# Seven half products instead of eight in the first product of a macaron block

## The edit

It acts in tiles 1 to 15. Two blocks of 128 rows and 1024 columns of the hidden layer form a group, so a tile has four groups. In a group, rows and weights are cut into halves of the 512 inputs (row halves A11, A12, A21, A22; weight blocks B11 to B22), and the four outputs are made from seven half products of four matmuls each, by Strassen's scheme in Winograd's form, where eight were used. GpSimd forms the sums of row halves (S1 to S4) and, once, the sums of weight blocks (T1 to T4). ScalarE copies product 1 from one PSUM bank to another. VectorE copies product 5 from PSUM to SBUF, adds product 6's bank to it into a third PSUM bank, and later adds the bank with product 7 to it for the third output. Seven row halves are split into high and low parts and transposed, in three pieces, where four were. The normalised rows come from VectorE instead of ScalarE; the order of the steps, the statistics (now for two blocks at a time) and the places of the Gram and q work in the step order are changed with it. A third PSUM bank takes the place of one of the second product's; the ring of transposed hidden blocks has five places instead of six.

```diff
+        PIECE = ((0, 512, 0), (512, 512, 8), (1024, 768, 16))
+
+        def row_half(k):
+
+            return fv[:, HD * k:HD * (k + 1)]
+
+        def hl_part(i, h):
+            at, w, _ = PIECE[i]
+            return hl[:, 2 * at + h * w:2 * at + (h + 1) * w]
+
+        def xT_block(K, k, h, c):
+
+            i = min(k // 2, 2)
+            return xT[:, K % 2, PIECE[i][2] + h * PIECE[i][1] // P + 2 * (k - 2 * i) + c, :]
+
+        B11, B12, B21, B22 = range(4)
+        T1, T2, T3, T4 = 1, 4, 5, 6
+        A11, A12, S3, A22, S1, S2, S4 = range(7)
...
+            def sum_rows(K):
+
+                tt = nc.gpsimd.tensor_tensor
+                pool.wait_ge(ln_v["F"], SUB + 2 * K + 2)
+                pool.wait_ge(ln_lo["F"], SUB + 3 * K)
+                tt(row_half(S1), row_half(S3), row_half(A22), ALU.add).then_inc(x_summed, 1)
+                pool.wait_ge(x_summed, 4 * K + 1)
+                tt(row_half(S3), row_half(A11), row_half(S3), ALU.subtract).then_inc(x_summed, 1)
+                tt(row_half(S2), row_half(S1), row_half(A11), ALU.subtract).then_inc(x_summed, 1)
+                pool.wait_ge(x_summed, 4 * K + 3)
+                tt(row_half(S4), row_half(A12), row_half(S2), ALU.subtract).then_inc(x_summed, 1)
...
+            def make_blocks(q):
+
+                tt, w = nc.gpsimd.tensor_tensor, wf[:, q]
+                tt(w[:, T3], w[:, B22], w[:, B12], ALU.subtract, saturate=False).then_inc(blocks_made, 1)
+                pool.wait_ge(blocks_made, 3 * q + 1)
+                tt(w[:, T2], w[:, T3], w[:, B11], ALU.add, saturate=False).then_inc(blocks_made, 1)
+                pool.wait_ge(blocks_made, 3 * q + 2)
+                tt(w[:, T4], w[:, B21], w[:, T2], ALU.subtract, saturate=False).then_inc(blocks_made, 1)
...
+            def product(G, dst, rows, block, start, done):
+                for c in range(2):
+                    for h in range(2):
+                        last = nc.tensor.matmul(dst[:], xT_block(G // 2, rows, h, c), wf[:, G % 2, block, c, :],
+                                                start=start and c == 0 and h == 0, stop=False,
+                                                skip_group_check=True)
+                last.then_inc(done, 1)
+
+            def fc(n, s):
+
+                G, t = SUB * (n - 1) + s // 4, s % 4
+                M, N = H[G % 2], H[(G + 1) % 2]
+                if t == 0:
+                    if G < 2:
+                        pe.wait_ge(blocks_made, 7 + G)
+                    if G % 2 == 0:
+                        for i in range(3):
+                            pe.wait_ge(xT_landed[i], 16 * (G // 2 + 1))
+                    pe.wait_ge(gelu_done, STEPS - 1 if G == 0 else STEPS + 4 * (G - 1) + 1)
+                    product(G, M, A11, B11, True, p1_done)
+                    if G == 0:
+                        pe.wait_ge(tsum_saved, 1)
+                    else:
+                        pe.wait_ge(gelu_done, STEPS + 4 * (G - 1) + 2)
+                    product(G, HG, S1, T1, True, p5_done)
+                if t == 1:
+                    pe.wait_ge(p1_copied, G + 1)
+                    product(G, M, S2, T2, False, p6_done)
+                    product(G, N, A12, B21, False, p2_done)
+                if t == 2:
+                    pe.wait_ge(c12_seeded, G + 1)
+                    product(G, M, S3, T3, False, p7_done)
+                    product(G, HG, S4, B22, False, p3_done)
+                if t == 3:
+                    pe.wait_ge(c22_made, G + 1)
+                    product(G, M, A22, T4, False, p4_done)
...
-                if j == 0 and n > 0:
-                    pe.wait_ge(x_sub, u - 2)
+                first, last_q = (j == 0, j == 3) if n == 0 else (s % 8 in (0, 2), s % 8 in (5, 7))
+                if first and n > 0:
+                    pe.wait_ge(x_sub, u - 3 if u < 6 else u - 1)
...
+            def high_F(K, i):
+                at, w, _ = PIECE[i]
+                if i == 0:
+                    act.wait_ge(ln_v["F"], SUB + 2 * K + 1)
                 else:
-                    if kind == "A":
-                        act.wait_ge(ln_r["A"], 2 * (k + 1))
-                        act.wait_ge(gram_ready, DC * k)
-                        if s < 2:
-                            act.wait_ge(ln_lo["F"], SUB * (k + 2))
-                    else:
-                        wait_turned(act, qT_landed, k)
-                        wait(act, ln_lo["Q"], SUB * k)
-                    nb, r = nbA[:, SUB * t + s:SUB * t + s + 1], rA[:, SUB * t + s:SUB * t + s + 1]
-                if s >= 2 and (kind, k) != ("F", 0):
-                    act.wait_ge(ln_lo[kind], SUB * k + s - 1)
-                nc.scalar.activation(buf[:, s % 2, :], X[:, SUB * t + s, :], ACT.Identity, bias=nb, scale=r
-                                     ).then_inc(ln_v[kind], 1)
-
-            def ln_high(kind, k, s, dst):
-                buf = ub if kind == "Q" or (kind == "F" and k == 0 and s >= 2) else vb
-                act.wait_ge(ln_v[kind], SUB * k + s + 1)
-                nc.scalar.activation(dst[:, 0, s, 0:D], buf[:, s % 2, :], ACT.Copy).then_inc(ln_hi[kind], 1)
+                    act.wait_ge(x_summed, 4 * K + 2 * i)
+                wait(act, xT_landed[i], 16 * K)
+                nc.scalar.activation(hl_part(i, 0), fv[:, at:at + w], ACT.Copy).then_inc(ln_hi["F"], 1)
+
+            def copy_p1(G):
+                act.wait_ge(p1_done, G + 1)
+                nc.scalar.activation(H[(G + 1) % 2][:], H[G % 2][:], ACT.Copy).then_inc(p1_copied, 1)
...
+                    src = (H[(G + 1) % 2][:], HG[:], gf[:, Q % G_RING, :], H[G % 2][:])[e]
+                    act.wait_ge((p2_done, p3_done, c22_made, p4_done)[e], G + 1)
...
+                            square(p, at - 2)
+                            square(p, at - 1)
+                    if t == 1:
+                        gelu(n, s - 1)
+                        high(n, s - 1)
+                        square(n, s - 1)
+                    if t == 2:
+                        for q in (s - 1, s):
+                            gelu(n, q)
+                            high(n, q)
+                    if t == 3:
+                        gelu(n, s)
+                        high(n, s)
+                        square(n, s - 2)
+                    rows(n, s, with_gram, with_q, nxt)
...
+            def row_A(k, s):
+                at = SUB * k + s
+                if s < 2:
+                    dve.wait_ge(ln_lo["F"], SUB + 3 * (2 * k + 2))
+                    dve.wait_ge(ln_r["A"], 2 * (k + 1))
+                else:
+                    dve.wait_ge(ln_lo["A"], SUB * k + s - 1)
+                V.tensor_scalar(vb[:, s % 2, :], X[:, at, :], rA[:, at:at + 1], nbA[:, at:at + 1], ALU.mult, ALU.add
+                                ).then_inc(ln_v["A"], 1)
+
+            def row_F(K):
+
+                p, at = K % 2, SUB * ((K // 2 + 1) % NT) + 2 * (K % 2)
+                dve.wait_ge(ln_r["F"], 4 * (K + 2))
+                dve.wait_ge(ln_lo["F"], SUB + 3 * K)
+                wait(dve, ln_lo["A"], SUB * min(K // 2, NT))
+                for i in range(2):
+                    c = 2 * p + i
+                    V.tensor_scalar(vb[:, i, :], X[:, at + i, :], rf[:, c:c + 1], nbF[:, c:c + 1], ALU.mult, ALU.add
+                                    ).then_inc(ln_v["F"], 1)
+
+            def low_F(K, i):
+                at, w, _ = PIECE[i]
+                dve.wait_ge(ln_hi["F"], SUB + 3 * K + i + 1)
+                V.tensor_tensor(hl_part(i, 1), fv[:, at:at + w], hl_part(i, 0), ALU.subtract
+                                ).then_inc(ln_lo["F"], 1)
+
+            def save_p5(G):
+                dve.wait_ge(p5_done, G + 1)
+                wait(dve, c22_made, G)
+                V.tensor_copy(E5[:], HG[:]).then_inc(p5_saved, 1)
+
+            def seed_c12(G):
+
+                dve.wait_ge(p6_done, G + 1)
+                dve.wait_ge(p5_saved, G + 1)
+                V.tensor_tensor(HG[:], H[G % 2][:], E5[:], ALU.add).then_inc(c12_seeded, 1)
+
+            def make_c22(G):
+                Q = STEPS + 4 * G + 2
+                dve.wait_ge(p7_done, G + 1)
+                wait(dve, sq_done, Q - G_RING + 1)
+                V.tensor_tensor(gf[:, Q % G_RING, :], H[G % 2][:], E5[:], ALU.add).then_inc(c22_made, 1)
...
+            def next_rows(n, s, with_q):
+
+                K = 2 * n
+                if s == 6:
+                    stats_F(n, 0, with_q)
+                if s == 8:
+                    ln_var("F", K + 1)
+                if s == 9:
+                    scale_F(K + 1)
+                if s == 10:
+                    row_F(K)
+                if s == 11:
+                    stats_F(n, 1, with_q)
+                if s == 12:
+                    low_F(K, 0)
+                if s == 13:
+                    low_F(K, 1)
+                    low_F(K, 2)
+                if s == 14:
+                    ln_var("F", K + 2)
...
+                        save_p5(G)
+                    if t == 1:
```

(129 more changed lines are left out.)

381 lines of the change are left out of this document (204 added, 177 removed).

## What the kernel has to compute

```python
def ternarize_weights(w):
    gamma = jnp.mean(jnp.abs(w))
    return jnp.sign(jnp.round(w / (gamma + EPS))) * gamma

def bitlinear(x, w):
    xn = layer_norm(x)
    x_hat = xn + stop_gradient(absmax_quant(xn) - xn)
    w_hat = w + stop_gradient(ternarize_weights(w) - w)
    return einsum('bsd,od->bso', x_hat, w_hat)

def ffn(x, w_fc, w_proj):
    h = bitlinear(x, w_fc)              # 512 -> 2048, the first product
    h = gelu(h, approximate=False)
    return bitlinear(h, w_proj)         # 2048 -> 512, the second product

def attn(x, W, b):
    q, k, v = split(x @ W + b, 3)
    qn = q / norm(q, axis=1); kn = k / norm(k, axis=1)
    return qn * sum(kn * v, axis=1)

x = x + 0.5 * ffn(layernorm(x), w_fc, w_proj)
x = x + attn(layernorm(x), W, b)
x = x + 0.5 * ffn(layernorm(x), w_fc, w_proj)
```

## Baseline

| | before |
|---|---|
| device time, median of three (us) | 1101.5 |
| profiled execution: its own time / span of the profile (us) | 1100.8 / 1099.0 |
| TensorE matmul busy (us, share) | 1076.9 (98%) |
| VectorE busy | 657.5 (60%) |
| ScalarE busy | 706.4 (64%) |
| GpSimd busy | 85.9 (8%) |
| granted TensorE clock, share of full | 1.00 |

### One profiled run, no edit

How to read it: one execution, slowest core, us unless ns; L and a number is a source line. 1 busy time by engine, 2 the same in 40 slices (tenths; PEclk the granted TensorE clock), 3 DMA queues, 4 the chain that set the end, 5 groups by cost and what they waited for, 6 DMA issues and landing times.

```text
span 1099.0 us, 16495 instructions
## 1 busy us (share of the span) xinstructions
PE 1076.9 (98%) x5444; PEld 509.8 (46%) x5444; DVE 657.5 (60%) x1547; ACT 706.4 (64%) x1576; POOL 85.9 (8%) x129
## 2 busy tenths in 40 slices
PE   3999999999999999999999999999999999999998
PEld 1444444545454455454544554454444444444443
DVE  7956676574566654766566646546655455654534
ACT  7766777676676745785766845735749466564764
POOL 0001101000002111000000011100000000000000
PEclk9999999999999999999999999999999999999999
DMA  9566756675555464464534645745647464463744
GB/s 344 120 113 123 177 113 119 122 134 116 91 102 112 99 136 97 76 117 87 106 69 95 113 109 117 161 88 94 141 87 139 90 129 103 92 135 67 135 96 96
DMA packets 389957, 127.99 MB, mean 116 GB/s; under 512 B 378864, under 2 KB 378864, under 8 KB 389360
## 3 DMA queue, kind: packets, MB, share of 16 engines
q1 hardware_dynamic: 383808, 111.20, 51.3%
q0 software_dynamic: 4512, 15.73, 4.8%
q10 hardware_dynamic: 1552, 0.01, 0.1%
HBM read 25.17 MB, written 8.39 MB: 31 GB/s over the span
## 4 chain that ended last, share of the span: by engine, by line
PE 93%; ACT 4%; DVE 1%; issue 1%; DMA 1%; POOL 0%; SPq 0%; ACTq 0%; DVEq 0%
PE H L410 38%; PE A L426 38%; PE S L464 8%; PE S L443 4%; PE SQ L538 2%; ACT scratch L632 1%; ACT qT L717 1%; PE SQ L550 1%; PE SQ L426 1%; ACT scratch L638 1%; PE SQ L546 0%; ACT scratch L646 0%; ACT dump L661 0%; DMA X<-x 0%; ACT xT L735 0%
## 5 line engine op out<-in xcount | busy, mean ns | idle before, releaser
L410 PE MATMUL H<-wf,xT 128*128 128x512 fp8e4 x2048 | 486.4, 380 | 2.9 <-DVE wf L1116 1.8
L426 PE MATMUL A<-wp,scratch 128*128 128x512 fp8e4 x2016 | 475.6, 379 | 0.0
L837 DVE SCALAR_TENSOR_TENSOR scratch<-scratch,kap 128x512 f16<-128x512 f32 x256 | 191.8, 751 | 328.0 <-ACT scratch L654 326.9
L646 ACT ACTIVATE scratch<-H,hscale 128x512 f32<-128x512 f32 x256 | 175.2, 684 | 321.7 <-PE H L410 320.5
L410 PEld LDWEIGHTS H<-wf,xT 128*128 128x128 f16 x2048 | 198.8, 98 | 241.8 <-DVE wf L1116 3.5
L426 PEld LDWEIGHTS A<-wp,scratch 128*128 128x128 f16 x2016 | 197.3, 98 | 237.8
L654 ACT ACTIVATE scratch<-scratch,kap 128x512 f16<-128x512 f32 x256 | 183.4, 717 | 4.5
L661 ACT ACTIVATE dump<-scratch 128x512 f32<-128x512 f32 x256 | 157.5, 615 | 0.0
L830 DVE TENSOR_TENSOR scratch<-scratch 128x512 f16<-128x512 f32 x128 | 87.3, 684 | 2.1 <-ACT scratch L638 1.8
L464 PE MATMUL S<-U,qT 128*128 128x512 f16 x384 | 88.1, 379 | 0.0
L632 ACT ACTIVATE scratch<-X,nbF,rf 128x512 f32<-128x512 f32 x64 | 51.6, 806 | 48.4 <-DVE nbF L824 29.7
(11 more groups left out here) (169 smaller groups left out, 539.7 us busy)
## 6 DMA issues: line engine op xcount, KB each, us to landing
out<-X SPq DMA_DIRECT2D x32, 256.0 KB, 2.4
X<-x POOLq DMA_DIRECT2D x14, 512.0 KB, 4.6
X<-wfT SPq DMA_DIRECT2D x4, 1024.0 KB, 9.3
scratch<-scratch SPq DMA_TRANSPOSE x256, 3.1
scratch<-WT POOLq DMA_DIRECT2D x12, 256.0 KB, 3.1
Gacc<-WT POOLq DMA_DIRECT2D x12, 256.0 KB, 3.1
X<-wpT SPq DMA_DIRECT2D x2, 1024.0 KB, 15.5
scratch<-wpT SPq DMA_DIRECT2D x2, 1024.0 KB, 16.1
```

What stands on the lines that cost most here:

```text
L410: last = nc.tensor.matmul(H[s % 2][:], xT[:, n % 2, DC * h + c, i * P:(i + 1) * P], wf[:, c, j * D:(j + 1) * D], start=(c == 0 and h == 0) ...
L426: last = nc.tensor.matmul(A_of(u)[:], GT[:, Q % T_RING, 4 * h + f, :], wp[:, 4 * j + f, :], start=(j == 0 and f == 0 and h == 0), stop=(j ...
L646: nc.scalar.activation(gf[:, Q % G_RING, :], H[s % 2][:], ACT.Gelu, scale=hscale[:, 0:1], accum_out=g_sum[:, n % 2, i, j:j + 1]).then_inc( ...
L837: V.scalar_tensor_tensor(g[:, D:2 * D], gf[:, Q % G_RING, :], kap[:, 0:1], g[:, 0:D], ALU.mult, ALU.subtract).then_inc(lo_done, 1)
```

## Forecast, written ahead of the run

TensorE was taken to bound the kernel, with 93% of the chain of waits. Removing 51.8 us of matmuls from 1101.5 gave about 1050 us; 22 us of new waits made 1072 us, range 1054 to 1097 us.

## On the chip

Change in run time: +1.6%.

The changed kernel takes 1118.8 us, the median of four executions (1116.06 to 1121.65), against 1101.6 us before. The ratio is 1.0156, with a 95% interval of 1.0144 to 1.0168: slower by about 17 us, where 51.8 us of matmuls were taken out. The profiled execution took 1121.65 us, and its span is 1119.8 us.

What follows compares the result with a forecast made beforehand.

Steps and rivals of the forecast that it cites:

- The saving: TensorE's first product, 60 groups: 240 matmuls fewer at 0.216 us each, 51.8 us.
- the bound of about 1050 us: Whole kernel: 1101.5 - 51.8 = about 1050 us if the change brings no new waits.
- what is given back: New TensorE waits over the whole kernel, 22 us in the likeliest case, added to 1050 us.
- VectorE's fill: VectorE's busy share after the change: about 90% in an early Gram stretch, 80% in a late plain one.
- The size of the waits in ordinary tiles: TensorE waits, expected in each tile's third group: 2 to 3 us in eight Gram tiles, about 1 us in seven others.
- that sum of 20 to 30 us: TensorE's expected waits on VectorE in all fifteen changed tiles, spread over the kernel: 20 to 30 us in all.
- late rows: Second half of a tile's rows, transposed just before it is needed: a little may be lost, no size given.
- The rival for a slower time: All 60 groups wait 1 us or more, VectorE saturated, GpSimd's sums late: about 1112 us; chance of slower 0.12.

## Looking back

### Why the prediction was wrong

The saving was judged rightly. It was put at 240 matmuls of 0.216 us, or 51.8 us: tile 11, where TensorE never waits, is 3.45 us shorter (16 matmuls), and the bound of about 1050 us stands. The whole error is in what is given back: 22 us were forecast, and 69 us were measured (1118.8 against 1049.8).

The main cause of the slower time: TensorE now waits for VectorE's in-order queue, which the change made fuller and on which TensorE depends more often. By the list of waits it stood 20.0 us for the new passes over PSUM, 8.0 us for a bank of the second product that VectorE frees, and 9.8 us for VectorE in the attention part; a further 11.5 us were GpSimd's first weight blocks. Beyond what was there before, the changed kernel has 58.0 us of idle time on TensorE and 13.5 us lost at the half clock, together more than the 51.8 us saved.

Kernels with part of the work left out, or in another order, show what each part is worth. With VectorE's three passes cut to 32 columns the kernel took 1096.6 us, 22.2 us less; with only VectorE's row work cut 1107.4 us, 11.4 us less. From the changed kernel down to the bound of 1049.8 us the 69 us go in these steps:

- Another order of the off-path work, nothing left out (GpSimd's row sums and first weight blocks earlier, the load of rows ahead of attention work, a chain of small VectorE operations a step later): 1118.8 to 1110.0 us, 8.7 us.
- VectorE's passes and row work cut on top: to 1076.7 us, 33.4 us. With only the first weight blocks made earlier instead of the whole new order, the same cut was worth 26.0 us (1115.1 to 1089.1 us).
- GpSimd's row sums and weight blocks cut on top: to 1065.6 us, 11.1 us.
- Not accounted for: 16 us.

So VectorE's added work is the largest part, but not the whole: 26 to 33 us of 69.

Point by point:

- VectorE's fill. About 90% was expected in an early stretch and 80% in a late one; 85% and 78% were measured (59.71 and 54.50 of 70 us). Its busy time rose by 206.6 us, where 124 us for the passes and 75 to 100 us for the row work were expected. Right.
- The size of the waits in ordinary tiles. 2 to 3 us in each of the Gram tiles (1 to 8) and about 1 us in each later one, 20 to 30 us in all, were expected "spread over the kernel". At these rates the eleven tiles without work on the attention part's sums would have 17 to 23 us. Tiles 1 to 4, 7 and 8 had 20.0 us and tiles 11 to 15 had 2.6 us, together 22.6 us. The sum was right for these tiles, the spread was not: tiles 1 to 3 had 16.1 of it.
- The step that failed is that sum of 20 to 30 us taken as the whole loss. Three terms were too small in it or missing. The way into tile 1, of which only "a little" for late rows was spoken: GpSimd makes seven weight blocks of 2.0 to 2.3 us each first, four of them behind a wait of 6.0 us for row statistics, and TensorE stood 11.7 us. The tiles 5, 6, 9 and 10, with work on the attention part's sums: 24.8 us, where 0.6 had been and the rates gave 6 to 8. And the clock, which had no term: 13.5 us. These three are 49.3 us, net of what was lost there before, which is the greater part of why the prediction was 46.8 us too low.
- A further term had no price of its own: GpSimd's sums beside VectorE. With the row sums cut to 16 columns the kernel took 1110.2 us, 8.6 us less.
- The rival for a slower time was VectorE saturated in every group, 1 us and more each, and GpSimd's sums late besides. The time ended near its 1112 us, but of its two conditions only GpSimd's lateness was seen, and that ahead of tile 1. The loss doesn't lie in every group: from tile 1 on 33 places have 0.3 us of idle time or more, and eleven of them, of 2 us and more, hold about 43 us.

How the attention tiles lose is seen in tile 5. TensorE in the changed kernel there (timeline: start us, us, engine, line, operation; L512 is the first product, L558 the second, and L650 the attention's, with only 2 columns a matmul):

```profile
371.30 1.03 PE L512 MATMUL HG<-wf,xT 128*128 128x512 fp8e4 x4
...
375.08 1.89 PE L558 MATMUL A<-wp,scratch 128*128 128x512 fp8e4 x8
381.27 1.87 PE L650 MATMUL SQ<-mu,U 128*128 128x2 f16 x64 [4.30 <-DVE scratch L1162]
383.00 1.87 PE L512 MATMUL H<-wf,xT 128*128 128x512 fp8e4 x4
```

VectorE ahead of L1162, the copy for which L650 waits (L949 is the statistics of the next rows, L1055 the split of hidden blocks):

```profile
378.02 1.28 DVE L949 BATCH_NORM_STATS2 st<-X 128x6 f32<-128x512 f32 x2 [3.01 <-DMA X<-x]
379.22 1.40 DVE L1055 SCALAR_TENSOR_TENSOR scratch<-scratch,kap 128x512 f16<-128x512 f32 x2
380.54 0.68 DVE L1162 COPY scratch<-SQ 128x384 f16<-128x384 f16 x3
```

VectorE stood 3.01 us for a load of rows, whose issue GpSimd had held back behind attention work (5.25 us of small scalings at 365.3 us). With the load issued ahead of that work, together with the other changes of order, tile 5 took 78.17 us for 83.34. The last row of TensorE shows the clock: four matmuls took 1.87 us for 1.03, at the granted level of 1.2 GHz instead of 2.4. By the trace's clock records it fell at 379.4 us, within the idle time and before the narrow matmuls, and came back at 386.2 us.

The longest stall after the start of tile 1 is in tile 10, 5.4 us, and it is no wait for a product's pass. VectorE there in the changed kernel, and TensorE behind it:

```profile
783.78 0.17 DVE L1217 TENSOR_SCALAR red<-red 128x4 f32<-128x4 f32 x1
...
789.18 0.16 DVE L1237 TENSOR_TENSOR kv<-kv,k 128x4 f32<-128x4 f32 x1
789.38 0.75 DVE L1055 SCALAR_TENSOR_TENSOR scratch<-scratch,kap 128x512 f16<-128x512 f32 x1
790.05 0.75 DVE L1105 SCALAR_TENSOR_TENSOR X<-A,cP,X 128x512 f32<-128x512 f32 x1
...
790.94 3.57 PE L558 MATMUL A<-wp,scratch 128*128 128x512 fp8e4 x8 [5.27 <-DVE X L1105]
```

From 783.78 to 789.34 us VectorE works through the nineteen small operations of the attention scale. Behind them stands L1105, which adds the second product to the rows and frees its bank, and the second product has two banks since the change. The same chain ran before the change, near 751 us, with no idle time on TensorE in that tile. How much of this stall the missing bank makes and how much the order of the queue, no run parts.

The start and the attention tiles could be seen in the change: GpSimd's queue before tile 1 holds seven operations over 1024 columns, and the attention part hangs on VectorE's order. The half clock could hardly be sized from the trace before, where TensorE ran at half pace only in its first matmuls (1.8 us lost).

What stays open: how the last 16 us above 1050 (with everything small, 1065.6 us) are shared between the banks, the ring, the attention work and the handshake's latency. No run parted them. The latency alone is small, since tiles 11, 14 and 15 of the changed kernel kept their handshakes and had 0.1 us of idle time or less each. What the half clock costs by itself was worked out from the distances of matmuls, not tried.

### What to carry to other kernels

When work is taken from the bounding engine and a handshake with a second engine put in its place, price what stands in the second engine's queue ahead of the handshake at its worst place, not the engine's average: 80% busy cost nothing in one tile, 66% cost 10.3 us in another. Work in that queue that was free before becomes a stall once the bounding engine waits on it several times in every group: here a column maximum of 2.27 us (a stall of 3.0 us behind it) and a chain of nineteen small operations, 5.6 us together (a stall of 5.4 us). Go through the one-time work and the special tiles as separate terms; here their idle time, 11.6 and 24.2 us beyond what was there before, was together more than the 22.6 us of the ordinary tiles.

### What the runs showed of the hardware

VectorE operations are stretched by GpSimd's beside them, but only some of them. In the changed kernel's view by line (durations in ns, min/median/max), the 2-element product cP:

```profile
L1085 DVE SCALAR_TENSOR_TENSOR cP<-pwP,cs,zP x32: 203/213/766, 100.1 to 1113.7; 128x2 f32<-128x2 f32 x32
```

Of its 32 executions, the ten that overlapped a GpSimd tensor operation had a median of 0.765 us, the others 0.212. It reads two tensors from SBUF. The seed of the second output, which reads one tensor from PSUM and one from SBUF, took 0.679 us beside GpSimd and 0.694 us alone. In tile 1 a split of 0.75 us took 2.48 us when a weight block started just ahead of it (timeline of the changed kernel):

```profile
103.60 2.01 POOL L415 TENSOR_TENSOR wf<-wf 128x1024 fp8e4<-128x1024 fp8e4 x1
103.68 2.48 DVE L1055 SCALAR_TENSOR_TENSOR scratch<-scratch,kap 128x512 f16<-128x512 f32 x1
```

It ended at 106.16 us, 0.55 us after GpSimd's block. The same split was stretched 18 times in the changed kernel, to between 0.92 and 2.48 us, and each time it ended 0.55 us after the GpSimd operation beside it: it stood still until that was through, it wasn't slowed in proportion. The other 47 executions of it that ran beside a GpSimd operation kept their 0.75 us. By the Trainium skill, "SBUF — State Buffer", section "Who interferes with whom", a VectorE instruction with two SBUF inputs contends with a GpSimd instruction that reads SBUF, while one with at most one SBUF input outside the two-port modes doesn't; the trace agrees on both sides, with the numbers above, but not every operation with two SBUF inputs beside GpSimd's was the one to wait.

The granted clock was at its full level of 2.4 GHz in every slice of the page before:

```profile
PEclk9999999999999999999999999999999999999999
```

Its first matmuls still followed each other 0.43 us apart until 27.2 us, which is half pace. In the changed kernel's profile the clock was at 1.2 GHz for 47.8 us, in eight stretches. The first is at the start; the other seven, 41 us, each came with idle time on TensorE or a run of narrow matmuls (11.7 us idle ahead of tile 1, 4.5 us in tile 5, 5.4 us in tile 10). A wait of 3.0 us at 172.4 us had none behind it. The cost in matmul distances was up to 4.4 us in a tile. By the Trainium skill, "TensorE: Matmul & The Clock Gate", section "What's actually happening", the clock is set by how busy the array has been recently; the trace agrees, since tiles 11 and 14, with 0.1 us of idle time or less, ran at the full level.
